# Prologue and loop entry reordered: places of turned blocks exchanged, second exp between the last high parts, first mask behind a shift

### What is the reference?

```python
h  = relu(layernorm(x));  hs = layer_norm(h, ln1);  ht = layer_norm(h_target, ln1)
q  = (ht @ Wq + bq) / sqrt(32);  k = hs @ Wk + bk;  v = hs @ Wv + bv
probs  = softmax(where(adj != 0, q @ k.T, -1e30))          # per head
ht = layer_norm(ht + (probs @ v) @ Wo + bo, ln2)
x  = x + ht + gelu(ht @ W1) @ W2
```

### What does the change do?

The two places of turned blocks are exchanged for every unit, with an order of its own for unit 0, and the FFN's banks are exchanged with them. The step w=1 of the loop is written out between the prologue's last steps on TensorE, ScalarE and VectorE: unit 0's first quarter is turned ahead of the last projection, the second exp runs between the last two high parts, and the last low part comes behind two masked minima of unit 1. The shift of step 5 stands ahead of the first mask. The first head's queries are loaded by two broadcast transfers in place of four. At the FFN's start the hidden low part stands ahead of the copies of the last sum and reciprocals, and TensorE's waits for these stand behind the first group of products.

```diff
@@ -318,17 +318,20 @@
                 return
             eng.wait_ge(s, value)
-        def turn_place(u, m):
-            return places[(u + (1, 0, 0, 1)[m]) % 2]
+        def turn_place(n, m):
+            if n == 0:
+                return places[(0, 0, 1, 0)[m]]
+            return places[(n + (0, 1, 1, 0)[m]) % 2]
         def product_place(u):
-            return places[u % 2]
-        def turned_bank(u, j):
-            return turn_place(u, j // 2)[j % 2][:].rearrange("p (s t) -> p s t", t=HALF)
+            return places[(u + 1) % 2]
+        def turned_bank(n, j):
+            return turn_place(n, j // 2)[j % 2][:].rearrange("p (s t) -> p s t", t=HALF)
         def half_of_turned(u, j):
             c, m = divmod(j // 2, TURNS // ROWS)
@@ -408,13 +411,13 @@
                 mask[:, b, :, :].bitcast(I32),
                 adj[bass.ds(pair * PAIR, PAIR), :].rearrange("(b p) n -> p b n", p=P)).then_inc(s, 16)
-        def load_queries(sp, pair, b, heads=slice(0, H), s=None):
+        def load_queries(sp, pair, b, heads=slice(0, H)):
             for quad in range(4):
                 sp.dma_start(
                     qst[HD * quad:HD * (quad + 1), b, heads, :].bitcast(F32),
                     parts_scr[QUADRANTS[quad], :, bass.ds(pair * PAIR, PAIR)].rearrange(
-                        "(h d) n -> d h n", d=HD)[:, heads, :]).then_inc(s_qst[b] if s is None else s, 16)
+                        "(h d) n -> d h n", d=HD)[:, heads, :]).then_inc(s_qst[b], 16)
         @block.sync
         def _(sp):
@@ -492,7 +495,11 @@
             sp.wait_ge(s_own, HG * (NG - 1))
             for r, n in enumerate(stored_until(DC)):
                 wait(sp, s_parts[r], 16 * n)
-            load_queries(sp, 0, 0, slice(0, 1), s_q0)
+            for half in range(2):
+                sp.dma_start(
+                    qst[2 * HD * half:2 * HD * (half + 1), 0, 0, :].bitcast(F32),
+                    parts_scr[half:half + 1, 0:HD, 0:PAIR].to_broadcast([2, HD, PAIR])).then_inc(s_q0, 16)
             stack_last(1)
             load_queries(sp, 0, 0, slice(1, H))
             stack_last(2)
@@ -886,7 +893,7 @@
                     wait(act, s_pv, i * BU + u - 1)
                 wait(act, s_trA, (i * BU + u) * len(SCALAR_FULLS) + at + 1)
-                act.activation(half_of_turned(u, j), turned_bank(u, j), ACT.Copy).then_inc(s_evA, 1)
+                act.activation(half_of_turned(u, j), turned_bank(i * BU + u, j), ACT.Copy).then_inc(s_evA, 1)
             def copy_context(i, u):
@@ -922,8 +929,14 @@
             exps(0, 0)
             high(6, 1)
             high(7, 0)
+            copy_full(0, 0, 1)
+            exps(0, 1)
             high(7, 1)
-            for w in range(1, BU):
+            copy_full(0, 0, 2)
+            exps(0, ROWS)
+            for j in (5, 6, 7):
+                copy_full(0, 0, j)
+            for w in range(2, BU):
                 step(0, w, True, False)
             for i in range(1, TRIPS):
                 for w in range(BU):
@@ -960,7 +973,7 @@
                         act.wait_ge(s_f2, GB * g)
                     for dst in (gel[:, f, :], gelh[:, f, :]):
-                        act.activation(dst, bank[4 + f % 2], ACT.Gelu_apprx_tanh).then_inc(s_g, 1)
+                        act.activation(dst, bank[6 + f % 2], ACT.Gelu_apprx_tanh).then_inc(s_g, 1)
             mask3(0)
             copy3(0)
@@ -1078,10 +1091,10 @@
             low(4)
             dve.tensor_reduce(part_sel[:], ident[:].rearrange("p (j d) -> p d j", d=HD), AX.X,
                               ALU.add).then_inc(s_psel, 1)
+            shift(5)
             dve.wait_ge(s_adj0, 16)
             m0 = mask[:, 0, :, :].rearrange("p a n -> p (a n)")
             dve.tensor_scalar(m0, m0.bitcast(I32), 0.0, NEG, ALU.is_equal, ALU.mult).then_inc(s_m0, 1)
-            shift(5)
             def copy_full(i, u, j):
@@ -1094,7 +1107,7 @@
                 if at == 0:
                     wait(dve, s_pv, i * BU + u - 1)
                 wait(dve, s_trD, (i * BU + u) * len(VECTOR_FULLS) + at + 1)
-                dve.tensor_copy(half_of_turned(u, j), turned_bank(u, j)).then_inc(s_evD, 1)
+                dve.tensor_copy(half_of_turned(u, j), turned_bank(i * BU + u, j)).then_inc(s_evD, 1)
             def masked_min(i, n):
@@ -1175,8 +1188,16 @@
             shift(7)
             masked_min(0, 3)
             low(6, (1,))
-            low(7)
-            for w in range(1, BU):
+            copy_full(0, 0, 0)
+            low(7, (0,))
+            masked_min(0, UCH)
+            masked_min(0, UCH + 1)
+            low(7, (1,))
+            copy_full(0, 0, 3)
+            masked_min(0, UCH + 2)
+            copy_full(0, 0, 4)
+            masked_min(0, UCH + 3)
+            for w in range(2, BU):
                 step(0, w, True, False)
             for i in range(1, TRIPS):
                 for w in range(BU):
@@ -1245,7 +1266,7 @@
                 if g >= 0:
                     dve.wait_ge(s_f2, GB * g + j + 1)
                     dve.wait_ge(s_xh, GB * g + j + 1)
-                    dve.tensor_tensor(xres[:, j, :], bank[6 + j % 2][:, 0:D], xres[:, j, :],
+                    dve.tensor_tensor(xres[:, j, :], bank[4 + j % 2][:, 0:D], xres[:, j, :],
                                       ALU.add).then_inc(s_y1, 1)
             def hidden_low(g):
@@ -1265,9 +1286,9 @@
             copy_full(TRIPS, -1, 0)
             copy_full(TRIPS, -1, 3)
             middle(0)
+            hidden_low(0)
             copy_sum(TRIPS, -1)
             copy_reciprocals(NPAIR - 1, -1)
-            hidden_low(0)
             for g in range(NG):
                 if g + 1 < NG:
                     middle(g + 1)
@@ -1391,10 +1412,18 @@
                 t = ROWS * n + c
                 if n == 0 and m == 0:
+                    pe.wait_ge(s_tc, len(STEPS) * DC)
+                elif n == 0 and m == 1:
+                    pe.wait_ge(s_evD, 1 + VECTOR_FULLS.index(0))
+                    pe.wait_ge(s_evA, 1 + SCALAR_FULLS.index(1))
+                elif n == 0 and m == 2:
                     pe.wait_ge(s_lo, len(STEPS) * DC)
-                elif n == 0 and m == 1:
-                    pe.wait_ge(s_tc, len(STEPS) * DC)
+                elif n == 0:
+                    pe.wait_ge(s_evA, 1 + SCALAR_FULLS.index(2))
+                    pe.wait_ge(s_evD, 1 + VECTOR_FULLS.index(3))
                 elif m == 0:
                     pe.wait_ge(s_evD, len(VECTOR_FULLS) * (n - 1) + 1 + VECTOR_FULLS.index(4))
@@ -1406,7 +1435,7 @@
                     pe.wait_ge(s_evA, len(SCALAR_FULLS) * n + 1 + SCALAR_FULLS.index(2))
                     pe.wait_ge(s_evD, len(VECTOR_FULLS) * n + 1 + VECTOR_FULLS.index(3))
-                elif n >= 1:
+                else:
                     pe.wait_ge(s_ctx, n)
                     wait(pe, s_sumc, (n - 1) // HG)
@@ -1501,7 +1530,7 @@
             pe.wait_ge(s_lo, (LAST_SOURCE + 1) * DC)
             for g in range(NG - 1):
                 pe.wait_ge(s_kst[g], 16 * 3 * HG)
-            pe.wait_ge(s_q0, 64)
+            pe.wait_ge(s_q0, 32)
             keys_ready(0)
             scores(0, 0)
             turn(6)
@@ -1513,10 +1542,19 @@
             project(6, 1)
             scores(0, 3)
             project(7, 0)
+            turn_probs(0, 0, 0)
+            pe.wait_ge(s_qst[0], 64)
+            keys_ready(1)
+            scores(0, UCH)
             project(7, 1)
-            pe.wait_ge(s_qst[0], 64)
+            scores(0, UCH + 1)
+            turn_probs(0, 0, 1)
+            scores(0, UCH + 2)
+            scores(0, UCH + 3)
+            turn_probs(0, 0, 2)
+            turn_probs(0, 0, 3)
             pe.wait_ge(s_psel, 1)
-            for w in range(1, BU):
+            for w in range(2, BU):
                 step(0, w, True, False)
             for i in range(1, TRIPS):
                 for w in range(BU):
@@ -1536,10 +1574,9 @@
                                        start=(c == 0), stop=(c == DC - 1))
                     mm.then_inc(s_wo, 1)
-            def drained():
+            def turns_copied():
                 pe.wait_ge(s_evD, NPAIR * H * len(VECTOR_FULLS))
                 pe.wait_ge(s_evA, NPAIR * H * len(SCALAR_FULLS))
-                pe.wait_ge(s_ctx, NPAIR * H)
             def turn3(g):
                 for c in range(DC):
@@ -1568,7 +1605,7 @@
                         pe.wait_ge(s_g, 2 * (g * FC + f - 1))
                     for c in range(DC):
                         at = slice(f * P, (f + 1) * P)
-                        mm = split_products(bank[4 + f % 2], (w1h_c[:, c, at], w1l_c[:, c, at]),
+                        mm = split_products(bank[6 + f % 2], (w1h_c[:, c, at], w1l_c[:, c, at]),
                                             (hidTh[:, c, :], hidTl[:, c, :]), c == 0, c == DC - 1)
                     mm.then_inc(s_f1, 1)
@@ -1585,7 +1622,7 @@
                             else:
                                 pe.wait_ge(s_gl, len(VECTOR_LOW) * g + VECTOR_LOW.index(f) + 1)
```

(10 more changed lines are left out.)

### What did one profiled run look like?

The page is one execution under the profiler, slowest core; times in us unless marked ns, Lnnn a source line. Parts: engine busy times, 40 slices in busy tenths (PEclk is TensorE's granted clock), DMA queues, the critical chain, the costliest instruction groups (busy, mean ns, idle before and its releaser), DMA issues.

```text
span 654.2 us, 19104 instructions
## 1 busy us (share of the span) xinstructions
PE 617.5 (94%) x7689; PEld 422.5 (65%) x7689; DVE 556.3 (85%) x1044; ACT 524.7 (80%) x802; POOL 257.8 (39%) x388
## 2 busy tenths in 40 slices
PE   4999899999999999999999999999999998999998
PEld 3565466666656666666666666666666666889887
DVE  6998799999999999999998999999989997675732
ACT  3667699999999999999999999999999975442641
POOL 3586056017404710750372065036315551631521
PEclk9999899999999999999999999999999998999999
DMA  8988830430060034006001500600181023030121
GB/s 297 341 206 191 303 81 10 142 63 3 11 195 10 3 103 110 2 11 195 11 2 61 152 3 12 185 19 2 24 294 53 24 86 96 32 97 33 33 64 34
DMA packets 39361, 58.72 MB, mean 90 GB/s; under 512 B 3149, under 2 KB 30698, under 8 KB 37098
## 3 DMA queue, kind: packets, MB, share of 16 engines
q1 hardware_dynamic: 39274, 57.50, 29.3%
HBM read 42.74 MB, written 8.46 MB: 78 GB/s over the span
## 4 chain that ended last, share of the span: by engine, by line
PE 54%; DVE 30%; issue 3%; ACT 1%; POOL 0%; DVEq 0%
DVE prob L1117 22%; PE score L1381 13%; PE pv L1438 9%; PE trA L1438 9%; DVE probT L1097 5%; PE pv L1421 3%; PE trA L1421 3%; PE score L1534 2%; PE trA L1558 1%; PE trA L1560 1%; PE trA L1559 1%; PE trB L1558 1%; PE trB L1449 1%; PE trB L1560 1%; PE trB L1559 1%
## 5 line engine op out<-in xcount | busy, mean ns | idle before, releaser
L1117 DVE CUSTOM_DVE_ANT_0 prob<-score,mask 128x1024 f32<-128x1024 f32 x256 | 307.8, 1221 | 32.8 <-PE score L1381 29.2
L875 ACT ACTIVATE prob<-prob,minrow 128x2048 f32<-128x2048 f32 x128 | 256.2, 2002 | 0.6 <-POOL minrow L748 0.6
L1381 PE MATMUL score<-kst,qst 128*128 128x512 f32 x512 | 173.0, 439 | 10.4 <-DVE minhalf L1117 8.3
L748 POOL TENSOR_SCALAR minrow<-minhalf 128x1 f32<-128x1 f32 x128 | 36.9, 288 | 281.5 <-DVE minhalf L1117 281.5
L681 POOL TENSOR_SCALAR mask<-mask 128x256 f32<-128x256 int32 x112 | 120.7, 1078 | 8.9
L1381 PEld LDWEIGHTS score<-kst,qst 128*128 128x128 f32 x512 | 81.5, 189 | 57.5 <-DVE minhalf L1117 37.7
L1421 PEld LDWEIGHTS pv<-ident,prob 64*128 64x128 f32 x1024 | 73.0, 138 | 41.6 <-DVE probT L1097 16.7
L1421 PEld LDWEIGHTS trA<-ident,prob 64*128 64x128 f32 x1024 | 73.3, 139 | 41.1 <-DVE probT L1097 16.0
L1421 PE MATMUL pv<-ident,prob 64*128 64x64 f32 x1024 | 88.0, 226 | 5.4 <-ACT probT L889 2.2
L1421 PE MATMUL trA<-ident,prob 64*128 64x64 f32 x1024 | 88.3, 227 | 4.5 <-DVE probT L1097 1.1
L1421 PE MATMUL trB<-ident,prob 64*128 64x64 f32 x1024 | 89.2, 228 | 0.0
(11 more groups left out here) (170 smaller groups left out, 975.8 us busy)
## 6 DMA issues: line engine op xcount, KB each, us to landing
mask<-in_adj SPq DMA_DIRECT2D x8, 2048.0 KB, 9.7
qst<-parts_scr SPq DMA_DIRECT2D x28, 256.0 KB, 9.9
kst<-qst SPq DMA_DIRECT2D x48, 128.0 KB, 2.4
parts_scr<-mask SPq DMA_DIRECT2D x6, 512.0 KB, 6.5
ctx_scr<-csum SPq DMA_DIRECT2D x16, 128.0 KB, 1.9
mask<-in_L_gnn_W SPq DMA_DIRECT2D x2, 1024.0 KB, 6.3
htin<-in_L_gnn_h_target SPq DMA_DIRECT2D x4, 512.0 KB, 4.0
mask<-in_x SPq DMA_DIRECT2D x4, 512.0 KB, 3.8
```

The costliest lines, as they stand in the source:

```text
L748: pool.tensor_scalar(minrow[:, t % (MR // 2):t % (MR // 2) + 1], minhalf[:, 2 * t % MR:2 * t % MR + 1], minhalf[:, (2 * t + 1) % MR:(2 * t ...
L875: act.activation(a, a, ACT.Exp, bias=minrow[:, t % (MR // 2):t % (MR // 2) + 1], scale=-1.0, accum_out=denrow[:, p % 2, c, h:h + 1]).then_ ...
L1117: dve.tensor_tensor_reduce(out=prob[:, PLACE[t % PR], half * CH:(half + 1) * CH], in0=score[n % 2][:], in1=mask[:, p % 2, c, half * CH:(ha ...
L1381: mm = pe.matmul(score[n % 2][:, k * GT:(k + 1) * GT], qst[:, p % 2, h, c * P:(c + 1) * P], kst[:, h, at:at + GT], start=True, stop=True)
```

### How long did it take before?

| | |
|---|---|
| median of 3 runs | 655.59 us (654.67 to 655.92) |
| profiled execution | time 656.03 us, span 654.2 us |
| mean granted TensorE clock | 0.995 |
| busy: TensorE, VectorE, ScalarE, GpSimd | 617.5, 556.3, 524.7, 257.8 us |
| chain that ended last, share of the span | TensorE 54%, VectorE 30%, issue 3%, ScalarE 1% |

### What was expected?

VectorE was taken to set the pace at the prologue's end and the loop's first units, waiting for TensorE and ScalarE. Gains and losses of 3.6 + 0.5 - 0.7 + 1.1 = 4.5 us gave 651.1 us, range 649.0 to 653.6 us.

### Faster or slower?

The edit hardly moved the run time (+0.4%).

The median is 657.21 us (655.11 to 658.46, 17 runs) against 654.54 us before (653.20 to 655.95, 17 runs on the same chips); the ratio is 1.004 with a 95% interval of 1.003 to 1.005. Forecast were 651.1 us. The profiled execution took 657.96 us, its span 656.2 us. Both profiled executions lie above their medians (656.03 us the one before), so what follows from the traces holds for these two executions.

A forecast was written before the change was run, and what follows sets the result against it.

The forecast's parts named there:

- The query load in two issues, and the shift ahead of the mask: Before the loop: the first masked minimum, idle 2.81 us before 57.04, should come about 0.5 us forward.
- Of 4.2 us of waits at the loop's entry 3.6 go: Prologue's last projections and first loop units: 3.6 of VectorE's 4.2 us of waits ahead of four operations should go.
- The second mask: GpSimd's conversion, wanted about 4 us earlier, would wait for the load and hold back one row minimum: 0.7 us lost.
- The hidden low part put first: Loop's end: put ahead of the sum's copy, it should start an estimated 1.1 us earlier, half of 2.21 us idle.
- The exchanged places cost nothing: Feed-forward part: its exchanged banks were forecast to cost nothing.
- The prediction's strongest way to the slow side: Loop: 0.1 us of wait in each of 62 remaining steps, 6.2 us, gives 657.3 us; slower by over 0.2%: chance 0.03.

### Why was the prediction wrong?

The main cause of the slowdown is the load of the first head's queries: as two transfers whose source has an outermost dimension of 2 it runs on 2 of the 16 DMA engines (share 0.12 to 0.13 in the microsecond from 54 to 55, where four plain transfers had 0.22 to 0.32) and lands 4.79 us behind its last issue instead of 1.89 us with four. With the four plain transfers put back, and all else of the change kept, the kernel took 652.95 us instead of 657.21 us; with the two transfers alone put into the old kernel it took 657.37 us, against 654.68 us of the old kernel beside it. A second loss, a wait for the second mask, took most of what the reordering gains: with plain transfers and the mask converted later the kernel took 649.62 us.

Point by point (lead and lag are those of the start of a masked minimum against the old kernel):

- *The query load in two issues, and the shift ahead of the mask, should bring the first masked minimum 0.5 us forward.* This is the step that failed. Only issues were counted, which cost 0.4 to 0.6 us each, and not the landing. TensorE waited 3.57 us, the first minimum came 2.60 us late instead of early, and the granted clock fell to 0.50 (1.2 GHz) within the wait and stayed there up to 64, so that the second came 4.88 us late. With plain transfers the first minimum comes 0.20 us early in one run and 0.01 us in another, about as much as the load was issued earlier (0.18 and 0.04 us): the shift ahead of the mask was worth nothing, since the first scores still wait for the queries. Nor were fewer issues worth anything by themselves: two transfers of 64 plain rows brought the first minimum 0.02 us ahead of that with four plain transfers. The Trainium skill, "DMA: Bandwidth & Descriptors", in the section "Why a DMA increments its semaphore by 16 and not by 1", has the rule: the number of engines is the largest, up to 16, that divides the slowest dimension above 1 of both sides. The traces agree, in share and in packets; two transfers of 64 plain rows, where the rule gives 16, had a share of 0.44, and the first scores at 55.98 instead of 58.30.
- *Of 4.2 us of waits at the loop's entry 3.6 go.* This was right, and a little low. With plain loads the loop's unit 2 starts 4.27 us earlier than before, of which 0.20 us stem from the first minimum.
- *The second mask, wanted about 4 us earlier than in the old kernel, costs 0.7 us.* The mechanism was right, the size was not. With plain loads the lead falls from 3.97 us at the end of unit 3 to 1.08 us at the third minimum of unit 4, so the mask costs 2.9 us; in the kernel as changed the lag grows there from 1.14 to 4.59 us, by 3.5 us. With the conversion begun two row minima later it costs nothing (649.62 us; the lead is 3.79 us at unit 4 and 3.83 us at the end). Its load was issued when it had been before, as forecast (at 75.36 us with plain loads, 75.43 in the old kernel), but two things were missing from the estimate. The mask took longer to land, 9.8 to 10.4 us behind its issue in the five runs with the new order, 8.6 and 8.4 us in the two with the old; at 8.6 us the wait of 2.01 us with plain loads would have been an estimated 0.8 us, close to the forecast. Why it took longer, no run shows. And the wait passes on through ScalarE's exp and the turning to TensorE, which was idle for 1.6 us with plain loads (2.2 us in the kernel as changed) and then ran a context product at half clock, 3.19 us (3.50 us) in the chain instead of 1.86. Where the two transfers read two different pieces of 32 rows, a wait of 2.03 us for the mask had the full clock behind it and cost 1.33 us, so the slow clock is about half of the 2.9 us.
- *The hidden low part put first gains 1.1 us, half of an idle time of 2.21 us.* It gained 1.17 us; no reason was given for the half, so the size is a guess that held. Another 1.25 us at the FFN's start is TensorE's clock, which was 0.72 in the old kernel's profiled run and full in the new one's; the old order with the two slow transfers had the full clock there as well, so it isn't the change's doing.
- *The exchanged places cost nothing, and no wait stays in every step.* Right: from the third minimum of unit 4 to the loop's last the lag goes from 4.59 to 4.53 us. The prediction's strongest way to the slow side, 0.1 us lost in each remaining step, gave 657.3 us. That the measured time is so near is coincidence: the loss lies in two places, and not in every step.

In the profiled runs: 4.88 us lost ahead of the second minimum, 4.03 us won by the first minimum of unit 2, 3.68 us lost from there to the loop's end, 2.42 us won at the FFN's start (half of it clock), which makes 2.1 us of the 2.0 us by which the spans differ. With the plain transfers put back the time was 652.95 us, inside the forecast range of 649.0 to 653.6 us, but with a gain of 1.7 us and not of 4.5 us, as the mask's term was too small.

### What carries over to other kernels?

Fewer transfers are not a faster load: look at the outermost dimension of both sides, and in the trace at the DMA share while the load runs (0.12 to 0.13 on two engines here, 0.22 to 0.44 otherwise) and at the number of packets. When work is pulled forward, list every load whose consumer comes forward while its issue stays, and follow the wait through to the engine that sets the pace; a consumer that can run later (here a conversion moved by two steps) costs one number to move and was worth 3.3 us. A wait of TensorE on the chain can bring the half clock behind it, which here cost as much again as the wait in some runs and nothing in another; price it as a range.

### What was unexpected of the hardware?

A wait of TensorE of 3.6 us was followed by 0.50 of the clock up to 64, about 6 us, which cost 2.3 us beside the wait. Nearly the same wait cost 1.4 us beside itself with the two transfers in the old kernel, and 1.6 us where the two transfers read two different pieces. At the second mask an idle time of 1.6 us, in the run with plain loads, was followed by half clock, and one of 1.7 us, in the run with two different pieces, by the full clock. What the clock adds to a wait therefore differs between runs of nearly the same order, and the lead that a change gives is better read at points of the loop than from the spans.
